# Mixed expert tiles of four 32-row units in place of two 64-row units

**Trace summary.** How to read it: one execution, slowest core, us unless ns; L and a number is a source line. 1 busy time by engine, 2 the same in 40 slices (tenths; PEclk the granted TensorE clock), 3 DMA queues, 4 the chain that set the end, 5 groups by cost and what they waited for, 6 DMA issues and landing times.

```text
span 938.5 us, 18386 instructions
## 1 busy us (share of the span) xinstructions
PE 817.9 (87%) x5654; PEld 647.7 (69%) x5660; DVE 632.9 (67%) x2675; ACT 504.9 (54%) x1292; POOL 542.8 (58%) x734
## 2 busy tenths in 40 slices
PE   6899999997776676767887779999999999998898
PEld 4677767885444344545665667777899999987776
DVE  3888785889997999999999473333322222425887
ACT  3677764589885787878777322111121122226673
POOL 2565544586661787878777215555455545336883
PEclk9999999999898597989999689999999999999999
DMA  9100001000000063000000552222422222140001
GB/s 292 49 1 2 2 1 45 2 1 0 1 2 0 2 277 128 1 24 23 3 24 29 191 190 76 37 38 37 100 40 37 38 36 39 18 106 3 12 24 57
DMA packets 37692, 46.68 MB, mean 50 GB/s; under 512 B 4391, under 2 KB 33679, under 8 KB 37596
## 3 DMA queue, kind: packets, MB, share of 16 engines
q1 hardware_dynamic: 29211, 35.77, 11.3%
q0 software_dynamic: 8384, 9.72, 6.7%
HBM read 34.06 MB, written 11.42 MB: 48 GB/s over the span
## 4 chain that ended last, share of the span: by engine, by line
PE 59%; DVE 23%; POOL 6%; issue 6%; ACT 4%; DMA 1%; another core or an unknown queue 1%; DVEq 0%; SPq 0%; POOLq 0%; ACTq 0%
PE ps L2731 12%; PE ps L2742 11%; DVE experts L1639 4%; DVE experts L1629 4%; PE ps L2224 3%; PE ps L2247 3%; PE ps L2142 3%; DVE m L1624 2%; DVE m8b L1634 2%; PE ps L2211 2%; PE ps L2234 2%; DVE mx L1621 2%; PE ps L2754 2%; DVE sm L1562 2%; PE ps L2517 1%
## 5 line engine op out<-in xcount | busy, mean ns | idle before, releaser
L1894 DVE COPY ptall<-experts 128x512 f32 x144 | 56.3, 431 | 129.8 <-PE ps L2731 109.5
L2731 PE MATMUL ps<-xnT,ptall 128*128 128x128 f32 x1024 | 119.6, 275 | 0.3 <-DVE ptall L1894 0.3
L2742 PE MATMUL ps<-experts,wk 128*128 x512 | 116.6, 380 | 1.5 <-ACT xkeep L1250 1.4
L2731 PEld LDWEIGHTS ps<-xnT,ptall 128*128 128x128 f32 x1024 | 116.9, 192 | 0.5 <-issue 0.5
L1240 ACT ACTIVATE wk<-ps 128x1024 f32<-128x1024 f32 x36 | 36.9, 1025 | 146.1 <-PE ps L2731 125.9
L2742 PEld LDWEIGHTS ps<-experts,wk 128*128 128x128 f32 x512 | 94.7, 190 | 17.1 <-issue 5.6
L764 POOL DMA_INDIRECT xn<-expert_in,rown x36 | 36.2, 1006 | 106.2 <-PE ps L2719 72.5
L789 POOL DMA_INDIRECT token_sum<-xkeep,dest x32 | 52.8, 1649 | 33.7 <-ACT xkeep L1250 25.3
L680 POOL TENSOR_TENSOR experts<-experts,mx 128x616 f32<-128x616 f32 x32 | 39.2, 1225 | 53.4 <-DVE experts L1639 53.1
L597 POOL TENSOR_TENSOR experts<-experts,rden 128x616 f32<-128x616 f32 x32 | 38.9, 1218 | 47.4 <-DVE rden L1419 47.4
L2142 PE MATMUL ps<-ones 128*128 128x256 bf16 x456 | 60.7, 291 | 5.8 <-POOL mone L552 5.8
(11 more groups left out here) (353 smaller groups left out, 2243.1 us busy)
## 6 DMA issues: line engine op xcount, KB each, us to landing
experts<-in_ew SPq DMA_DIRECT2D x16, 1024.0 KB, 11.4
x<-in_x SPq DMA_DIRECT2D x1, 2048.0 KB, 10.9
xkeep<-in_bw SPq DMA_DIRECT2D x2, 1024.0 KB, 7.1
expert_in<-xkeep SPq DMA_DIRECT2D x8, 256.0 KB, 4.1
x<-token_sum SPq DMA_DIRECT2D x8, 256.0 KB, 3.9
out<-x SPq DMA_DIRECT2D x7, 256.0 KB, 2.2
token_sum<-x SPq DMA_DIRECT2D x4, 256.0 KB, 2.5
token_sum<-x SPq DMA_DIRECT2D x1, 1024.0 KB, 4.4
```

The lines of the kernel that those rows point to most:

```text
L1894: ins = nc.vector.tensor_copy(tilew[:, v, c, :], experts[:, bass.ds(e * EW + (c * FF + v * 512), 512)])
L2731: ins = nc.tensor.matmul(ps[j % 2][:, v, k * P:(k + 1) * P], tilew[:, v, c, k * P:(k + 1) * P], xTb[j % 3][:, c, :], start=c == 0, stop=c ...
L2742: ins = nc.tensor.matmul(bank(4)[:, 0:D], hidT[j % 2][:, k * P:(k + 1) * P], experts[:, bass.ds(e * EW + (E * EW + k * D), D)], start=k == ...
```

**Timings so far.**

- time, median of 3 runs: 938.68 us (938.63 to 940.53)
- the profiled execution's own time: 940.34 us
- its span: 938.5 us
- mean granted clock: 0.954 of full speed
- TensorE matmuls busy: 817.9 us (87% of the span)
- VectorE busy: 632.9 us (67%)
- ScalarE busy: 504.9 us (54%)
- GpSimd busy: 542.8 us (58%)
- share of TensorE in the chain that ended last: 59%
- wide tiles' first layer (L2731), matmuls: 119.6 us
- second layer of the wide tiles (L2742), matmuls: 116.6 us
- weight copies on VectorE (L1894), 144: 56.3 us

**Computes.**

```python
def _L2_ffn_ref(x, router_w, w1, w2):    # HID 256, FFN 1024, E 8, K 2, N 2048
...
    x_flat = x.reshape(N, H)
    C = max(1, int(CAP_FACTOR * N / E * K))
    logits = x_flat @ router_w.T
    probs = jax.nn.softmax(logits, axis=-1)
    top_v, top_i = jax.lax.top_k(probs, K)
    top_v = top_v / jnp.sum(top_v, axis=-1, keepdims=True)
    out = jnp.zeros_like(x_flat)
    for k in range(K):
        eid = top_i[:, k]
        gate = top_v[:, k]
        onehot = jax.nn.one_hot(eid, E, dtype=jnp.int32)
        pos = jnp.take_along_axis(jnp.cumsum(onehot, axis=0), eid[:, None], axis=1)[:, 0] - 1
        keep = pos < C
        slot = jnp.where(keep, eid * C + pos, E * C)
        buf = jnp.zeros((E * C + 1, H), dtype=x.dtype).at[slot].add(x_flat * keep[:, None].astype(x.dtype))
        expert_in = buf[:E * C].reshape(E, C, H)
        h = jax.nn.gelu(jnp.einsum('ech,ehf->ecf', expert_in, w1), approximate=False)
        y = jnp.einsum('ecf,efh->ech', h, w2)
        tok = y.reshape(E * C, H)[jnp.minimum(slot, E * C - 1)]
        out = out + tok * (gate * keep.astype(x.dtype))[:, None]
    return out.reshape(B, T, H)
```

**Change tried.** The units become 32 rows, four to a mixed tile, each unit with its own expert. There are 28 wide and 6 mixed tiles (at places 5, 9, 13, 17, 21 and 25), 34 in all where there were 36. Unit 0 reads its weights in place, unit 1 has its first layer in `tilew` and its second in a buffer of its own as before. VectorE copies the weights of units 2 and 3 into the space of `x`, the first layers before the tile and the second layers into the same buffers when the tile's first layer is done. The matmuls of a mixed tile are issued for four column groups of 32 in turn. A mixed tile's result was scattered first for one unit and then for the other; now it is scattered first for the rows that are a token's first choice and then for those that are a second choice, the other rows going to a spare row each time, and VectorE works out these destinations.

```diff
@@ -28,14 +28,14 @@
 CAP = int(1.25 * B * S / E * 2)
 DROP = KEYS - 64
 PADDED = KEYS + 16 - DROP
-UNIT = 64
+UNIT = 32
 UNITS = P // UNIT
-WIDE = 32
-MIXED_AT = (3, 6, 9, 12)
+WIDE = 28
+MIXED_AT = (5, 9, 13, 17, 21, 25)
 MIXED = len(MIXED_AT)
 MT = WIDE + MIXED
 OWNERS = WIDE + UNITS * MIXED
-assert B * S * 2 // UNIT + E - 1 <= UNITS * MT and UNITS * MIXED >= E
+assert B * S * 2 // UNIT + E - 1 <= UNITS * MT and UNITS * MIXED >= E * (UNITS - 1)
 PAIRS = B // 2
 ITEMS = 2 * GR
 BIG = 1e38
...
@@ -262,7 +262,8 @@
         xe = [v.rearrange("p (t d) -> p t d", t=TB) for v in post[0:2]]
         xeT = post[2].rearrange("p (c s) -> p c s", c=CH)
         ye = post[3].rearrange("p (t d) -> p t d", t=TB)
-        w2b = xkeep[:, 0:8, :].rearrange("p t d -> p (t d)")
+        unit_w2 = xkeep[:, 0:8, :].rearrange("p t d -> p (t d)")
+        unit_w = [x[:, 8 * k:8 * k + 8, :].rearrange("p t d -> p (t d)") for k in range(UNITS - 2)]
         onehot = [w[:, 0:2, :].rearrange("p c s -> p (c s)").bitcast(bf16).rearrange("p (v n) -> p v n", n=P) for w in wk]
         onehot3 = wk[0][:, 2:4, :].rearrange("p c s -> p (c s)").bitcast(bf16).rearrange("p (v n) -> p v n", n=P)
         spots = ptall[:, 0:2 * TT * MT].bitcast(bf16).rearrange("p (q i j) -> p q i j", i=2, j=MT)
@@ -296,11 +297,11 @@
 
         def scattered(j):
 
-            return 16 * sum(UNITS if i in MIXED_AT else 1 for i in range(j % 3, j + 1, 3))
+            return 16 * sum(2 if i in MIXED_AT else 1 for i in range(j % 3, j + 1, 3))
 
         def landed(j):
 
-            return 16 * (min(j // 3 + 1, MT // 3) + j // 3)
+            return 16 * (min(j // 3 + 1, (MT + 2 - j % 3) // 3) + j // 3)
 
 
         L = (0, 3, 4)
@@ -378,7 +379,7 @@
         m_g = counted("m_g")
         m_y = counted("m_y")
         m_ys = counted("m_ys")
-        m_tp, m_tc, m_w2 = Share(sc_d.sem, SC), Share(tk_s.sem, SC), Share(mk_s, 1)
+        m_tp, m_tc, m_w2 = Share(sc_d.sem, SC), Share(tk_s.sem, SC), Share(mk_s, SC - 1)
         s_bw2 = sem("s_bw2")
         k1p, k1s, v1p, v1s, k2p, v2p, tsp = (sem(n) for n in ("k1p", "k1s", "v1p", "v1s", "k2p", "v2p", "tsp"))
         fc, fr, fn, ft, fk, fm, fd = (sem(n) for n in ("fc", "fr", "fn", "ft", "fk", "fm", "fd"))
...
@@ -526,7 +527,7 @@
                 sp.dma_start(bc3, a["bc3"].partition_broadcast(P)).then_inc(s_w[7], 16)
                 sp.dma_start(xkeep[:, 13:14, :], a["b2"].partition_broadcast(P)).then_inc(s_w[7], 16)
                 for u in range(3):
-                    sp.wait_ge(s_st[u], scattered(MT - 3 + u))
+                    sp.wait_ge(s_st[(MT - 3 + u) % 3], scattered(MT - 3 + u))
                 sp.wait_ge(s_kd, STORES)
                 for b in range(B):
                     if b >= 4:
@@ -780,8 +781,8 @@
                         if i:
                             gp.wait_ge(s_st[(i - 1) % 3], scattered(i - 1))
                         if i in MIXED_AT:
-                            gp.indirect_dma_start(acc_d, bass.IndirectOffsetOnAxis(ap=dest[0:UNIT, at:at + 1], axis=0),
-                                                  ysb[u][0:UNIT, :], None, compute_op=ALU.add).then_inc(s_st[u], 16)
+                            gp.indirect_dma_start(acc_d, bass.IndirectOffsetOnAxis(ap=dest[:, at:at + 1], axis=0),
+                                                  ysb[u], None, compute_op=ALU.add).then_inc(s_st[u], 16)
                             gp.wait_ge(s_st[u], scattered(i) - 16)
                             gp.indirect_dma_start(acc_d, bass.IndirectOffsetOnAxis(ap=dest[:, MT + at:MT + at + 1], axis=0),
                                                   ysb[u], None, compute_op=ALU.add).then_inc(s_st[u], 16)
@@ -1871,6 +1872,8 @@
                 c5.link(nc.vector.scalar_tensor_tensor(v1, vt, float(P), bank(2)[:, 0:MT], ALU.mult, ALU.add))
                 c5.step(nc.vector.tensor_scalar(v2, vt, 15.5, -2048.0, ALU.is_ge, ALU.mult))
                 c5.link(nc.vector.tensor_scalar(v3, vt, 31.5, -2048.0, ALU.is_ge, ALU.mult))
+                second_choice, apart = small[:, 256:256 + MIXED], small[:, 272:272 + MIXED]
+                c5.step(nc.vector.tensor_scalar(second_choice, vt[:, 0:MIXED], 31.5, None, ALU.is_ge))
                 c5.link(nc.vector.tensor_tensor(v4, v2, v1, ALU.add))
                 nc.vector.tensor_tensor(rown[:, :], v4, v3, ALU.add).then_inc(inv_s.sem, 1)
                 past = ptall[:, 5 * MT:5 * MT + (E - 1) * OWNERS].rearrange("p (n e) -> p n e", e=E - 1)
@@ -1888,22 +1891,37 @@
                     if j:
                         half = m_h if v == 0 else m_hh
                         ve.wait_ge(half.sem, half.past(j))
-                    at = owner(j, UNITS - 1)
+                    at = owner(j, 1)
                     e = ve.value_load(eid[0:1, at:at + 1], min_val=0, max_val=E - 1)
                     for c in range(CH):
                         ins = nc.vector.tensor_copy(tilew[:, v, c, :],
                                                     experts[:, bass.ds(e * EW + (c * FF + v * 512), 512)])
                     ins.then_inc(m_w.sem, 1)
 
-                def unit_weights(j):
+                def unit_copy(dst, j, g, at):
+                    e = ve.value_load(eid[0:1, owner(j, g):owner(j, g) + 1], min_val=0, max_val=E - 1)
+                    for q in range(4):
+                        ins = nc.vector.tensor_copy(dst[:, q * 512:(q + 1) * 512],
+                                                    experts[:, bass.ds(e * EW + (at + q * 512), 512)])
+                    return ins
+
+                def units_first(j):
                     m = MIXED_AT.index(j)
                     if m:
                         ve.wait_ge(m_y.sem, m_y.past(MIXED_AT[m - 1] + 1))
-                    at = owner(j, UNITS - 1)
-                    e = ve.value_load(eid[0:1, at:at + 1], min_val=0, max_val=E - 1)
-                    for q in range(4):
-                        ins = nc.vector.tensor_copy(w2b[:, q * 512:(q + 1) * 512],
-                                                    experts[:, bass.ds(e * EW + (E * EW + q * 512), 512)])
+                    else:
+                        ve.wait_ge(s_kd, STORES)
+                    for g in range(2, UNITS):
+                        ins = unit_copy(unit_w[g - 2], j, g, 0)
+                    ins.then_inc(m_w2.sem, 1)
+
+                def unit_second(j):
+                    unit_copy(unit_w2, j, 1, E * EW).then_inc(m_w2.sem, 1)
+
+                def units_second(j):
+                    ve.wait_ge(m_h.sem, m_h.past(j + 1))
+                    for g in range(2, UNITS):
+                        ins = unit_copy(unit_w[g - 2], j, g, E * EW)
                     ins.then_inc(m_w2.sem, 1)
 
                 def hidden_turned(j):
@@ -1921,9 +1939,12 @@
                 c5.link(nc.vector.tensor_tensor(v3, v2, iota[:, P + 4 * TT:P + 4 * TT + MT], ALU.mult))
                 nc.vector.tensor_tensor(dest[:, 0:MT], rown[:, :], v3, ALU.add).then_inc(inv_d, 1)
                 ve.wait_ge(inv_d, 1)
-                nc.vector.tensor_scalar(dest[:, MT:MT + MIXED], dest[:, 0:MIXED], cols[:, 20:21], cols[:, 21:22],
-                                        ALU.mult, ALU.add).then_inc(inv_d, 1)
                 tile_weights(0, 0)
+                nowhere = iota[:, P + 4 * TT:P + 4 * TT + MIXED]
+                c5.link(nc.vector.tensor_tensor(apart, nowhere, dest[:, 0:MIXED], ALU.subtract))
+                c5.link(nc.vector.tensor_tensor(apart, apart, second_choice, ALU.mult))
+                c5.link(nc.vector.tensor_tensor(dest[:, MT:MT + MIXED], nowhere, apart, ALU.subtract))
+                nc.vector.tensor_tensor(dest[:, 0:MIXED], dest[:, 0:MIXED], apart, ALU.add).then_inc(inv_d, 1)
             if phases >= 6:
                 def gate_slots():
 
@@ -1942,9 +1963,12 @@
                     if j >= 2:
                         tile_weights(j - 1, 1)
                         tile_weights(j - 1, 0)
+                    if j in MIXED_AT:
+                        units_first(j)
                     if j - 1 in MIXED_AT:
-                        unit_weights(j - 1)
+                        unit_second(j - 1)
                     if j - 2 in MIXED_AT:
+                        units_second(j - 2)
                         hidden_turned(j - 2)
                     ve.wait_ge(m_xp.sem, m_xp.past(j + 1))
                     nc.vector.tensor_copy(xTb[j % 3], bank(5)[:, 0:D].rearrange("p (c s) -> p c s", c=CH)
@@ -2747,15 +2771,18 @@
                 def first_mixed(j):
                     pe.wait_ge(m_xs.sem, m_xs.past(j + 1))
                     pe.wait_ge(m_g.sem, m_g.past(j - 1))
+                    pe.wait_ge(m_w2.sem, m_w2.past(3 * MIXED_AT.index(j) + 1))
                     e = pe.value_load(eid[0:1, owner(j):owner(j) + 1], min_val=0, max_val=E - 1)
                     for v in (1, 0):
                         pe.wait_ge(m_w.sem, m_w.past(2 * j + 2 - v))
                         for c in range(CH):
```

(33 more changed lines are left out.)

**Predicted.** The prediction took the expert stage to be bound by TensorE, with matmuls back to back. It summed 938.7 - 11.7 (tiles) + 0.6 (small VectorE operations) = 927.6 us and predicted 927.5 us, between 924 and 935.

**Effect.** Change in run time: -1.2%.

| | before | with the change |
|---|---|---|
| time, median | 939.5 us (938.63 to 940.53, 4 runs) | 927.54 us (923.95 to 929.01, 4 runs) |
| the profiled execution's own time | 940.34 us | 926.96 us |
| its span | 938.5 us | 925.2 us |
| granted clock | 0.954 | 0.952 |

The ratio of the times is 0.9876, with a 95% interval of 0.9852 to 0.9899: 1.24% faster, some 11.7 us. The prediction had 927.5 us.

What follows compares the result with a forecast made beforehand.

Steps and rivals of the forecast that it cites:

- The term that carried it: Expert stage, TensorE's path: four wide tiles out at 7.24 us, two mixed tiles in at 8.64 us, -11.7 us.
- Four column groups at the price of two: Mixed tiles' matmuls on TensorE: four 32-column matmuls run side by side as two 64-column ones do, half of 0.053 us per instruction.
- the risk: Second layer of mixed tiles: 0.053 us is TensorE's instruction limit, 3.4 becomes 6.8 us, six times, 948 us; slower overall 0.15.
- The extra copies on VectorE: Mixed tiles: sixteen 512-column copies each, some 6 us, expected off the path; second layer's eight (3.0 us) in idle time.
- The small operations at the head of the stage: Routing and start of the expert stage: a few small VectorE operations, put at +0.6 us.

**Why the prediction was right.**

**The term that carried it.** The forecast took the expert stage as TensorE's own time: four wide tiles out at 7.24 us each, two mixed tiles in at 8.64 us each, -11.7 us; with 0.6 us for small operations ahead of the stage it came to 927.6 us. This is the main cause, and it is shown: with the change TensorE is busy 200 of the 200 us from 600 to 800 us, its steps are 7.25 us for a wide tile and 8.59 us for a mixed tile of four units, and with two wide tiles put back the kernel took 943.64 us against 927.54, with 14.42 us more between the third tile and the last in the trace. The timed gain was 1.24%, 11.7 us of 939.5, with an interval of 1.01% to 1.48%, 9.5 to 13.9 us. That the median of 927.54 us meets the forecast to 0.1 us is luck: the four runs lie between 923.95 and 929.01 us, and the trace has the three terms below, of both signs, that the forecast did not have.

**Four column groups at the price of two.** The forecast rested on four matmuls of 32 columns running side by side, with the risk that 0.053 us is TensorE's least time for one instruction, which would have made it 948 us. In the trace four matmuls with their four weight loads go by in 0.21 us, 0.027 us for one instruction, so the risk did not come. That the overlap is needed was measured by issuing the same matmuls one unit after the other: 972.96 us, slower than the kernel before, since the second layer of each mixed tile took 11.4 us in place of 3.6. The Trainium skill, "TensorEngine Tiling (Array Packing)", section Tiling Modes, lists four independent tiles of 128 rows by 32 columns; the trace agrees, with four starts within 0.02 us.

**The extra copies on VectorE.** The forecast had them off the path: one set a tile ahead, the other in a gap of 2.91 us. VectorE got 35 us more work in all, and the copy of the turned hidden values still began 1.07 us behind the start of the transposes, as before. The eight copies took 2.77 us rather than the 3.0 forecast and ended at 602.71 us, 0.1 us before the turned hidden values were copied. With only a quarter of the columns of these two units copied the kernel took 928.67 us, no less; with copies in pieces of 128 columns, 5.14 us in place of 2.77, it took 932.36 us. So the term was right, with 1.8 us of room behind it.

**The small operations at the head of the stage.** The forecast gave them 0.6 us. From the copy behind the routing's matmuls to the turn of the second tile's rows the trace has 8.32 us against 7.46, 0.86 us more. Four small operations that now stand between the first tile's weights and its rows on VectorE make 0.67 us of it; 0.18 us lie ahead of these weights, where there is one more operation and larger tables of the units' owners.

**Three things that the forecast did not have.** The first is TensorE's clock in the first tile's step. This step took 5.40 us, with a mean granted clock of 0.69 of full speed, so part of it ran at the lower of the two levels of 1.2 and 2.4 GHz; in the kernel before it took 3.82 us at 1.00. Ahead of it TensorE idled 2.52 us with the change and 1.84 before. The first line is of the kernel with the change, the second of the kernel before:

```profile
559.61 0.66 PE L2743 MATMUL ps<-ident,xn 128*128 128x128 f32 x2 [2.52 <-DVE xnT L1974]
...
561.74 0.41 PE L2719 MATMUL ps<-ident,xn 128*128 128x128 f32 x2 [1.84 <-DVE xnT L1950]
```

All four variants of the changed kernel idle there too, 2.49 to 2.62 us. Three of them took 5.45 us for the step at 0.69, and the one with a quarter of the copies took 3.82 us at 1.00, behind 2.58 us of idle time. So the 1.6 us come and go, but they stand in four of five profiles with the longer wait, which is the change's own. Whether the wait brings them is not shown: there is one profile of the kernel before, and none with the change in which the wait is short.

The second is a stall that the kernel before had at its first mixed tile, the fourth of the order, and that cost it about 1 us. VectorE idled 6.83 us and ScalarE 6.42 us, where later tiles have some 2 and 3.3 to 5.2 us, behind a releaser that the profile only calls remote, and TensorE waited 0.57 us for weights:

```profile
580.41 1.02 ACT L1240 ACTIVATE wk<-ps 128x1024 f32<-128x1024 f32 x1 [6.42 <-remote]
...
581.00 1.31 DVE L1894 COPY ptall<-experts 128x512 f32 x3 [6.83 <-remote]
```

These are rows of the kernel before. Its steps there were 7.64 and 8.97 us, where 7.25 and 8.32 are regular. None of the five profiles with the first mixed tile at place 5 has such a stall. Whether every execution of the kernel before has it, and whether moving the first mixed tile removed it, one profile of that kernel cannot tell. With it the 13.2 us between the third tile and the last second layer close: 11.9 us for the tiles, 1.0 us for the stall and 0.2 us in the step of the second tile.

The third is no work of the change. The 3.0 us by which the profile after is ahead at the end of the routing are not the change's: kernels with the same work up to there came to that point between 550.2 and 556.0 us, the one with a quarter of the copies last of all.

**What to carry to other kernels.**

Where a stage is a chain of equal steps on one engine, read the step from two marks of the timeline, and price a change in whole steps; it held here to 0.1 us. Padding can be bought back by packing smaller units into one step, as long as the units' matmuls are issued in turn over the column groups: the same matmuls unit by unit cost 45 us. Then ask of the engine that feeds the step not how busy it is but which gap the new work must fit: 2.8 us went into a gap of 2.9 for nothing, and 5.1 us, past the gap and the 1.8 us for which TensorE had other work, did not.

**What the runs showed of the hardware.**

TensorE overlaps matmuls of different column groups even when they are not neighbours, but only over a short distance. With four records of one group in a row (two matmuls of the program), 32 columns with 512 streamed, the other groups' first matmuls started 0.01 to 0.04 us behind it, ahead of the first group's own second, which started 0.45 us later, though all three of the first group's later ones stand before them in the program; the layer lost 0.04 us of 3.6. With 16 records in a row of 256 streamed columns, the next group's first started less than 0.01 us behind the 13th of the group ahead, at both seams whose two groups can be told apart in the trace and in all six mixed tiles; the layer took 11.4 us, where no overlap at all would have been 4 x 3.45 = 13.8. In both layers, then, a group was passed with three of its own records still to start, and in the second never with more. That a group can be passed once no more than three are left fits both numbers, but it is worked out from these two lengths, and no run with another tests it. The Trainium skill, "TensorE: Matmul & The Clock Gate", section Part 3: Packing small matmuls — row/col tiling, calls the matmuls strict FIFO, in program order at start and end, with no reordering. The starts in this trace do not agree with that across column groups: the measurement decides.

The mean duration of a matmul with 256 streamed columns was 380 to 382 ns whether the stationary side had 32, 64 or 128 columns, and whether one, two or four ran abreast.

Short copies are dear: 2048 columns in 16 pieces of 128 took 2.25 us, and two such sets 5.14 us with 0.40 us between them, where eight copies of 512 took 2.77 us for the same data.
